# A fused decoder layer on eight cores: the order of the gate, the step size, the C rows, the cross-attention keys and the weight products is changed

**Profile.** The page is one execution under the profiler, slowest core; times in us unless marked ns, Lnnn a source line. Parts: engine busy times, 40 slices in busy tenths (PEclk is TensorE's granted clock), DMA queues, the critical chain, the costliest instruction groups (busy, mean ns, idle before and its releaser), DMA issues.

```text
span 65.6 us, 1302 instructions; the slowest of 8 cores (64.0 to 65.6 us)
## 1 busy us (share of the span) xinstructions
PE 59.3 (90%) x437; PEld 47.7 (73%) x437; DVE 41.4 (63%) x127; ACT 30.2 (46%) x94; POOL 28.2 (43%) x56
## 2 busy tenths in 40 slices
PE   4998999959999998689999999999999999999910
PEld 1386778748888885454778786686589999999900
DVE  4545986998999999887353745144346555455560
ACT  2565097689959793023536500432036334443200
POOL 4698929999989998300020000011003994000000
PEclk9999999999999999999999997579999999999999
DMA  0929959798999973600000000000000000000001
GB/s 0 141 62 275 198 58 248 215 368 292 357 292 236 302 200 113 237 0 0 0 10 0 0 0 0 0 0 0 0 0 10 0 0 0 0 0 0 0 0 40
DMA packets 3674, 6.00 MB, mean 91 GB/s; under 512 B 466, under 2 KB 1236, under 8 KB 3668
## 3 DMA queue, kind: packets, MB, share of 16 engines
q1 hardware_dynamic: 3524, 5.88, 34.8%
q10 hardware_dynamic: 144, 0.05, 0.3%
HBM read 5.86 MB, written 0.07 MB: 90 GB/s over the span
## 4 chain that ended last, share of the span: by engine, by line
PE 63%; DVE 17%; DMA 7%; issue 6%; POOL 2%; SPq 1%; DVEq 0%; POOLq 0%
PE bank L918 11%; PE bank L910 10%; DVE hs L1049 8%; PE bank L585 7%; DMA wm<-in_w_mamba_dram 7%; PE bank L690 4%; PE bank L812 3%; PE bank L829 2%; POOL hs L401 2%; PE bank L614 2%; PE bank L697 2%; DVE acc L1152 2%; PE bank L820 2%; DVE du L1030 1%; PE bank L606 1%
## 5 line engine op out<-in xcount | busy, mean ns | idle before, releaser
L918 PE MATMUL bank<-x4t,w 128*128 128x128 f32 x64 | 12.2, 278 | 0.0
L910 PE MATMUL bank<-w,hid 128*128 128x128 f32 x64 | 11.9, 276 | 0.0
L585 PE MATMUL bank<-idle 128*128 128x512 bf16 (+2 forms) x29 | 10.0, 441 | 1.0 <-POOL idle L333 1.0
L563 ACT ACTIVATE hid<-bank,cv 128x128 f32<-128x128 f32 x16 | 5.9, 368 | 10.0 <-PE bank L918 10.0
L918 PEld LDWEIGHTS bank<-x4t,w 128*128 128x128 f32 x64 | 9.6, 192 | 0.4 <-DVE x4t L1139 0.4
L1161 DVE TENSOR_SCALAR hid<-bank,cv 128x128 f32<-128x128 f32 x16 | 5.6, 350 | 6.4 <-PE bank L918 6.4
L1049 DVE TENSOR_TENSOR_SCAN hs<-dA,bank 128x512 f32<-128x512 f32 x8 | 9.3, 1204 | 0.3 <-ACT dA L484 0.3
L910 PEld LDWEIGHTS bank<-w,hid 128*128 128x128 f32 x64 | 9.5, 192 | 0.0
L484 ACT ACTIVATE dA<-bank,negA 128x126 f32<-128x126 f32 x32 | 8.6, 388 | 0.2 <-DVE bank L1032 0.2
L690 PE MATMUL bank<-diag_bn,du_t 128*128 128x256 f32 x28 | 7.3, 389 | 0.3 <-DVE du_t L1041 0.3
L585 PEld LDWEIGHTS bank<-idle 128*128 128x128 bf16 x29 | 3.5, 128 | 3.2 <-issue 1.7
(11 more groups left out here) (244 smaller groups left out, 113.3 us busy)
## 6 DMA issues: line engine op xcount, KB each, us to landing
w<-in_W_dram SPq DMA_DIRECT2D x1, 2048.0 KB, 13.2
b2b<-in_b_dram SPq DMA_DIRECT2D x1, 512.0 KB, 6.0
ws<-in_w_self_dram SPq DMA_DIRECT2D x1, 260.0 KB
wm<-in_w_mamba_dram SPq DMA_DIRECT2D x2, 128.0 KB, 4.5
wc<-in_w_cross_dram SPq DMA_DIRECT2D x1, 256.0 KB, 3.6
wm<-in_w_mamba_dram SPq DMA_DIRECT2D x1, 161.0 KB, 4.1
X<-in_x_dram SPq DMA_DIRECT2D x1, 64.0 KB, 2.3
CT<-in_ctx_t_dram SPq DMA_DIRECT2D x1, 64.0 KB, 4.0
```

Source lines behind the costliest of these rows:

```text
L563: nc.scalar.activation(hid[:, f % 8, :], p_hid[f % 4][:, 0:T], ACT.Relu, bias=col("b1", f)).then_inc(hid_even, 1)
L585: nc.tensor.matmul(dst[:, 0:n * P], idle[:, :].to_broadcast([P, P]), idle[:, :].to_broadcast([P, n * P]), start=True, stop=True)
L910: nc.tensor.matmul(p_exp[e % 3][:, 0:D], hid[:, f % 8, :], w2[:, f, :], start=(f % FT == 0), stop=(f % FT == FT - 1)).then_inc(exp_ps, 1)
L918: nc.tensor.matmul(p_hid[f % 4][:, 0:T], w1[:, f // FT, (f % FT) * P:(f % FT + 1) * P], x4t[:, :], start=True, stop=True).then_inc(hid_ps, 1)
```

**Old kernel.**

| | us |
|---|---|
| time, median of 3 (lowest, highest) | 67.22 (66.6, 67.44) |
| the profiled execution's own time | 67.69 |
| span of that execution, slowest core | 65.6 |
| spans of the eight cores | 64.0 to 65.6 |
| busy: PE, DVE, ACT, POOL | 59.3, 41.4, 30.2, 28.2 |

**Task.**

```python
# 1. a Mamba block on the normalised x
xp, z = split(x @ in_proj_w.T, 2)                 # 256 channels each
u = silu(causal_conv(xp, conv_w, 4 taps) + conv_b)
ssm = u @ x_proj_w.T                              # B (16), C (16), one raw step size
delta = clip(softplus(ssm[..., 32:] @ dt_proj_w.T + dt_proj_b), 0.001, 0.1)
state = exp(delta * A) * state + delta * B * u    # along 64 steps, 16 states per channel
y = sum_n(C_n * state_n) + u * D
y = layernorm(y) * norm_w + norm_b
x = x + (y * silu(z)) @ out_proj_w.T
# 2. cross-attention, 16 heads, block-causal mask, on a context of the same length
q, k, v = layernorm(x) @ Wq + bq, ctx @ Wk + bk, ctx @ Wv + bv
x = x + softmax(q k^T / sqrt(8), masked) v @ Wo + bo
# 3. self-attention with one head, then eight gated experts (128 -> 512 -> 128)
h = layernorm(x); h = h + attention(h); gates = softmax(h @ Wg + bg)
x = x + h + sum_e(gates_e * (relu(h @ W1_e + b1_e) @ W2_e + b2_e))
```

**Patch.** Six things are moved or done in another way:

- `z` is multiplied ahead of the convolution; its half `hz` is formed by ScalarE, not VectorE. The filler matmuls at "u" go from 10 to 8.
- The step size: exponential straight from PSUM with scale and bias by ScalarE, then the clamp by VectorE, then the log. Before, VectorE scaled and clamped first. `du` is formed in two halves, with the clamped `p_delta` between them.
- The split of C: VectorE rounds once, TensorE subtracts the rounded part in PSUM (`less`, a negative identity), ScalarE copies the next part, twice. C of pair 0 is made directly from `u` (`p_c0`), as B of pair 0 already was.
- D times u stands ahead of the injections without waiting for k; `p_gates` is fed later; spread(4) comes earlier.
- k and `wqc` are multiplied behind the last state; `kt` and `kx` follow there. The filler at "y" is gone. v goes behind the first injection.
- `wqkt` is multiplied where `wvt` and `fbias` were, these where `wqkt` was, and `wvo` behind the probabilities' transposes.

```diff
 # POOL: the last two diagonals of the convolution behind xnt; kx behind the last weighing
-            for k in range(TAPS):
-                diagonal(k)
+            diagonal(0)
+            diagonal(1)
             nc.gpsimd.tensor_tensor(xnt[:, :], xct[:, :], rsb[:, :], ALU.mult).then_inc(xnt_ready, 1)
+            diagonal(2)
+            diagonal(3)
...
             weigh_even(STEPS - 2)
+            pool.wait_ge(k_ready, 1)
+            for b in range(B):
+                last = nc.gpsimd.tensor_tensor(kx[:, b], ...)
+            last.then_inc(kx_ready, 1)
 # ACT
+            act.wait_ge(z_ps, 1)
+            nc.scalar.activation(tz[:, :, :], pz, ACT.Tanh, scale=0.5).then_inc(tanh_z, 1)
+            nc.scalar.activation(hz[:, :, :], pz, ACT.Copy, scale=0.5).then_inc(z_ready, 1)
             nc.scalar.activation(tu[:, 1, :], p_conv[:, 0:T], ACT.Tanh).then_inc(tanh_u, 1)
             nc.scalar.activation(tu[:, 0, :], ..., ACT.Tanh).then_inc(tanh_u, 1)
-            nc.scalar.activation(tz[:, :, :], ..., ACT.Tanh, scale=0.5).then_inc(tanh_z, 1)
             nc.scalar.preload_act_table_set("natural_log_exp_and_others")
+            for h in range(NH):
+                nc.scalar.activation(p_e[h][:, 0:T], p_dt[:, 0:T], ACT.Exp, bias=col("dt_b", h),
+                                     scale=dtc[:, h:h + 1]).then_inc(exp_dt, 1)
             for h in range(NH):
                 act.wait_ge(dt_clamped, h + 1)
-                nc.scalar.activation(de[:, h, :], de[:, h, :], ACT.Exp, bias=col("dt_b", h)).then_inc(exp_dt, 1)
-            for h in range(NH):
-                act.wait_ge(exp_dt, h + 1)
                 nc.scalar.activation(de[:, h, :], de[:, h, :], ACT.Ln, bias=one[:, :]).then_inc(ln_dt, 1)
+            act.wait_ge(less_ps, 1)
+            nc.scalar.activation(bc[32:64, :], p_ssm[0:32, 0:T], ACT.Copy).then_inc(split, 1)
...
             decays(0)
             decays(1)
-            copy_c(0)
+            act.wait_ge(c0_ps, 1)
+            nc.scalar.activation(Cs[:, 0], p_c0[:, 0:K * T], ACT.Copy).then_inc(cs_ready, 1)
+            act.wait_ge(less_ps, 2)
+            nc.scalar.activation(bc[64:96, :], p_ssm[0:32, 0:T], ACT.Copy).then_inc(split, 1)
             decays(2)
...
             act.wait_ge(wqc_ps, 1)
+            nc.scalar.activation(kt[:, :, :], ..., ACT.Identity, bias=col("x_bk")).then_inc(k_ready, 1)
             nc.scalar.activation(wqc[:, :], p_wqc, ACT.Copy).then_inc(wqc_ready, 1)
 # DVE
-            for h in range(NH):
-                nc.vector.tensor_scalar(de[:, h, :], p_dt[:, 0:T], dtc[:, h:h + 1], dtop[:, h:h + 1], ALU.mult,
-                                        ALU.min).then_inc(dt_clamped, 1)
             nc.vector.tensor_copy(b_t[:, :], p_bt[:, 0:N]).then_inc(bt_ready, 1)
+            for h in range(NH):
+                dve.wait_ge(exp_dt, h + 1)
+                nc.vector.tensor_scalar(de[:, h, :], p_e[h][:, 0:T], EXP_TOP, None, ALU.min).then_inc(dt_clamped, 1)
             dve.wait_ge(ssm_ps, 1)
-            nc.vector.tensor_copy(bc[0:32, :], p_ssm[0:32, 0:T]).then_inc(split_step, 1)
-            nc.vector.tensor_tensor(rem[32:64, :], p_ssm[0:32, 0:T], bc[0:32, :], ALU.subtract).then_inc(split_step, 1)
-            nc.vector.tensor_copy(bc[32:64, :], rem[32:64, :]).then_inc(split_step, 1)
-            nc.vector.tensor_tensor(bc[64:96, :], rem[32:64, :], bc[32:64, :], ALU.subtract).then_inc(split, 1)
+            nc.vector.tensor_copy(bc[0:32, :], p_ssm[0:32, 0:T]).then_inc(split, 1)
+            dve.wait_ge(ln_dt, 1)
+            times_dt(0)                       # du[:, h] = max(de[:, h], DT_MIN) * u[:, h]
             dve.wait_ge(ln_dt, 2)
-            nc.vector.scalar_tensor_tensor(out=du[:, :, :], in0=de[:, :, :], scalar=DT_MIN, in1=u[:, :, :], ...)
             nc.vector.tensor_scalar(p_delta, de[:, :, :], DT_MIN, None, ALU.max).then_inc(delta, 1)
+            times_dt(1)
 # PE
-            direct product of B, pair 0; k; v
-            pe.wait_ge(dt_clamped, NH)
-            pe.wait_ge(du_ready, 1)
+            direct(p_b0, 0, (0, 1)).then_inc(b0_ps, 1)
+            less_part(0)                      # p_ssm -= bc[0:32], on top of what the bank holds
+            direct(p_c0, N, (0,))
+            less_part(1)                      # p_ssm -= bc[32:64]
+            direct(p_c0, N, (1,)).then_inc(c0_ps, 1)
             for h in range(NH):
+                pe.wait_ge(du_ready, h + 1)
                 last = nc.tensor.transpose(p_dut[:, h * P:(h + 1) * P], du[:, h, :], ident[:, :])
+            D times u into p_y
...
             inject(1)
-            pe.wait_ge(split, 1)
+            v
+            pe.wait_ge(split, 3)
             spread(0)                         # now pair 1 alone
             inject(2)
             inject(3)
-            feed_gates()
             spread(2)
+            spread(4)
             inject(4)
...
             inject(6)
-            inject(7)
+            feed_gates()
             spread(6)
+            inject(7)
...
             add_state(STEPS - 2, (0, 1), last_one=True).then_inc(y_ps, 1)
+            nc.tensor.matmul(p_k[:, 0:T], xwk, CT[:, :, :], start=True, stop=True)
+            nc.tensor.matmul(p_wqc, cm[:, :], xwq, start=True, stop=True).then_inc(wqc_ps, 1)
-            keep_warm("y", bank[1])
...
-            nc.tensor.matmul(p_wvt, fwv, cm[:, :], start=True, stop=True)
-            nc.tensor.matmul(p_fbias, fwo, col("f_bv"), start=True, stop=True).then_inc(bias_ps, 1)
+            for i, w in enumerate((fwq, fwk)):
+                last = nc.tensor.matmul(p_wqkt[:, i * D:(i + 1) * D], w, cm[:, :], start=True, stop=True)
             scores of the four quarters
-            wqkt; wvo
+            wvt; fbias
...
             turn_probs(3)
+            pe.wait_ge(fbias_ready, 1)
+            nc.tensor.matmul(p_wvo, wvt[:, :], fwo, start=True, stop=True).then_inc(wvo_ps, 1)
             weigh_values(1)
```

More of the change, by code:

```diff
@@ L59, in decoder_layer @@
     ADD_AT = 11
-    WARM = {"x": 26, "rs": 2, "xu": 2, "u": 10, "y": 4, "gated": 6,
+    WARM = {"x": 26, "rs": 2, "xu": 2, "u": 8, "gated": 6,
             "q": 4, "ov": 14, "ot": 3, "x2": 2, "x2r": 10, "xs": 6, "fprobs": 8, "fpt": 8,
@@ L65, in decoder_layer @@
     DT_MIN, DT_MAX = 0.001, 0.1
-    DT_TOP = math.log(math.expm1(DT_MAX))
+    EXP_TOP = math.expm1(DT_MAX)
     MASKED = -1e30
@@ L101, in decoder_layer @@
         pick = sb("pick", [96, 2 * N], BF16)
+        less = sb("less", [64, 32], BF16)
         cm = sb("cm", [P, P])
@@ L204, in decoder_layer @@
         p_dtw, p_dt, p_bt, p_b0, p_dut = bank[4], bank[5], bank[6], bank[2], bank[5]
-        p_delta, p_k, p_v = bank[4][:, 0:NH * T], bank[7], bank[3][:, 0:B * D]
+        p_delta, p_k, p_v = bank[4][:, 0:NH * T], bank[0], bank[3][:, 0:B * D]
+        p_c0, p_e = bank[6], (bank[4], bank[1])
         p_c, p_dbu = (bank[0], bank[3]), [bank[i] for i in (1, 2, 5, 6)]
@@ L230, in decoder_layer @@
         rsb_ps, rsb_ready, z_ps, dtw_ps, dtc_ready = semaphores("rsb_ps rsb_ready z_ps dtw_ps dtc_ready")
[L231 to L246, removed]
@@ L254, in decoder_layer @@
[L254 to L258, removed]
+        halved, tanh_z, dt_clamped, exp_dt, ln_dt = semaphores("halved tanh_z dt_clamped exp_dt ln_dt")
@@ new lines, in decoder_layer @@
+        delta, decay, y_ps, y_ready, q_ps = semaphores("delta decay y_ps y_ready q_ps")
+        probs, probs_t, fv_ps, fv_ready, fneg = semaphores("probs probs_t fv_ps fv_ready fneg")
+        fprobs, hid_ps, exp_ps, hid_even, gexp = semaphores("fprobs hid_ps exp_ps hid_even gexp")
+        idle_ready, conv_ps, v_ps, bias_ps, tap_pool = semaphores("idle_ready conv_ps v_ps bias_ps tap_pool")
+        wvt_ready, wvo_ps, u_ready, dt_ps, wvo_ready = semaphores("wvt_ready wvo_ps u_ready dt_ps wvo_ready")
@@ new lines, in decoder_layer @@
+        ssm_ps, split, c_ps, norm_scaled, yt_ps = semaphores("ssm_ps split c_ps norm_scaled yt_ps")
+        gated, back_ps, x2t_ready, vx_ready, pt_dve = semaphores("gated back_ps x2t_ready vx_ready pt_dve")
+        scores, pv_ps, ov_ready, ov_t, ot_ready = semaphores("scores pv_ps ov_ready ov_t ot_ready")
+        cross_ps, fscores, fpn_ready, fp_t, fpt_ready = semaphores("cross_ps fscores fpn_ready fp_t fpt_ready")
+        fat_ps, x4t_ready, hid_odd, gate_ps, gate_ready = semaphores("fat_ps x4t_ready hid_odd gate_ps gate_ready")
@@ new lines, in decoder_layer @@
+        res_ps, dve_zeros, sz_step, cs_ready, weighted_pool = semaphores(
+            "res_ps dve_zeros sz_step cs_ready weighted_pool")
+        y_last_ready, stats, taps, state, centred = semaphores("y_last_ready stats taps state centred")
+        ones_ready, xu0_ready, recip, x2_ready, acc_first = semaphores("ones_ready xu0_ready recip x2_ready acc_first")
+        gmaxed, normed_3, heads_ready, x1_t, wqc_ready = semaphores("gmaxed normed_3 heads_ready x1_t wqc_ready")
+        q_raw_ready, rsb2_ps, qt_ready, neg_max, shift_ps = semaphores("q_raw_ready rsb2_ps qt_ready neg_max shift_ps")
@@ new lines, in decoder_layer @@
```

(167 more changed lines are left out.)

35 lines of the change are left out of this document (4 added, 31 removed).

**Forecast.** From u to the end of the states, the prediction took a chain of small operations, then VectorE, as the bound. Front -1.1, late keys +0.4 and weight products -0.2 gave -0.9, or 66.3 us, range 65.3 to 67.1.

**Effect.** New time over old: 0.9943, so faster.

The changed kernel takes 66.67 us (median of 20 executions, 66.51 to 67.62), the kernel before 67.30 in the same series: ratio 0.9943, 95% interval 0.9921 to 0.9965. That is 0.4 us less by the ratio and 0.6 by the medians, where 0.9 was forecast. The ratios leave out the executions that are over 1.5% above the fastest of their kernel or have one half of the chip over 1% longer at a lower clock.

The account below looks back on a forecast made before the run.

Parts of the forecast that it names:

- The front: From u to the first scan: earlier step size and du_t start the first scan near 13.85 instead of 14.97, -1.1 us.
- Whatever starts the first scan earlier moves the end of y by as much: From u to the end of the states: VectorE scans and weighs without a gap, so y gains the first scan's 1.1 us.
- TensorE fits below VectorE's pace: From u to the end of the states: TensorE's work, in the new order too, stays below VectorE's pace; no separate size.
- The late keys of the cross-attention: Behind y: kx is ready near 29.0, the bias scores hold TensorE until 29.9, x1 is ready at 29.5; +0.4 us.
- The weight products: Behind the scores: wqkt and wvo make room for shorter wvt and fbias, the four maxima then bind; -0.2 us.

**Why the prediction was wrong in its size.**

The main cause of the measured gain is TensorE's clock. In 52 of 64 executions of the kernel before, one core or more had a mean clock of 0.974. In the traces that is half clock (1.2 GHz) for 3.4 us behind the cross-attention's softmax. Such a core is about 1.0 us longer (65.2 us in the median against 64.2) and such an execution takes 67.28 us in the median; the changed kernel had one in 3 of 20. Without such a core both take 66.67 us. The exchange of the weight products (products of weights alone, for the second attention) did this: put alone into the kernel before, it gave 0.9936 (0.9908 to 0.9963), as much as the whole change (0.9943), with the loss of clock in 1 of 12 executions; taken out of the changed kernel, it left 0.9976 (0.9925 to 1.0028), with the loss in 7 of 12. All the rest of the change, taken together, added nothing that could be measured; its parts cancel, as below.

**The front, forecast at -1.1 us.** The step size came earlier as forecast: the clamped delta starts 1.25 us sooner behind the first projection. The step that failed is the next: du_t, the transposed product of step size and u from which the injections are made, was to be copied near 13.8 on the slowest core of the trace, against 14.63 before. It ended at 14.62 on the same core, and on core 0 of both kernels, counted from the first projection, 0.2 us sooner than before. The new direct products and subtractions of C stand on TensorE ahead of du's transposes, which started 0.92 us after du was ready. The first scan still gained 0.62 us where 1.1 was forecast, but the second waits for the injection made from du_t, and from the third scan on the gain was 0.36.

**"Whatever starts the first scan earlier moves the end of y by as much."** This failed. Of the 0.36 us left, POOL's last product of states and C lost 0.33, starting 0.48 us behind its scan instead of 0.15, and y came 0.02 earlier. With the keys put back ahead of POOL's products it started 0.15 behind again. With the transposes of du moved ahead of the rest of C, the first scan came 0.56 us earlier still and y 0.39 later: the first odd product waited 0.76 us for TensorE, which had itself stood idle for 0.60 us until du_t was copied. So the forecast that TensorE fits below VectorE's pace was wrong as well: in the changed kernel VectorE waited 0.62 us for the transposes and 0.17 for the second injection.

**The late keys of the cross-attention, forecast at +0.4 us.** Right in size and cause: x1's transpose stands behind the scores that wait for `kx`, and from y to it the path takes 3.01 us instead of 2.65. With the keys put back (and D times u moved with them) the kernel took 66.17 us instead of 66.67; the forecast did not have the 0.33 us that the same move cost on POOL.

**The weight products, forecast at -0.2 us by the path.** The sign was wrong. On the path they cost 0.07 us (9.70 to 9.77 from x1's transpose to x2, the output of the cross-attention), in both kernels they were tried in. What they brought, by the clock, the forecast had not looked for, though the profile before had it in view: PEclk read 7579 in four slices, and two cores were at 0.974.

The forecast sum was thus -0.9 on the path; the path became 0.40 us longer up to the experts and 0.28 up to its end. That the executions without a lost clock are nevertheless equal has a second part. Their longest core takes 64.6 us in the median before and 64.9 in the changed kernel, and the device time exceeds it by 2.04 us before and by 1.76 in the changed kernel (2.07 with only the weight products exchanged, 1.73 with only these in the old order). So something else in the change takes 0.3 us off what lies outside the spans. What it is was not tried and stays open; equal times here are two changes that happen to cancel.

The half clock's cause is shown as far as the order of these products; which of the three moves does it was not told apart. What in that order holds the clock is open. TensorE's busy share does not tell it: ahead of four of the five traced falls it reads 1.00 in each microsecond from 36 us on, ahead of the fifth 0.88 in the last one, and the order that kept the clock has such a microsecond of 0.88 too. The weight loads' busy time does not tell it either: from 36 to 38 us it reads 1.59 of 2 on a core that lost the clock and 1.73 on another core of the same execution that kept it. What the timelines show is where the work lies: `wvo`'s product starts 3.3 us behind x1's transpose in the old order and 6.6 in the new, and the clock falls 9.1 to 10.1 behind it. The Trainium skill ("TensorE: Matmul & The Clock Gate", "What's actually happening") states that a monitor of how busy TensorE was recently sets its clock to one of two levels. The traces agree on the levels, 0.50 and 1.00; a lack of work ahead of the fall they do not show, with the busy share at 0.88 or more.

**What to carry to other kernels.**

- When the slowest core sets the time, look at the clock and span of every core before pricing a change by the path: here two cores of eight were 1 us longer for a reason that was in no chain of waits, and an exchange of a few small products that made the path 0.07 us longer won 0.6%.
- Before moving work to an engine because another one is the limit, add up the engine's rows between the two points: TensorE took over part of the split of C and a direct product, and of the 1.25 us that the step size had gained 0.9 were gone by the third scan.
- Work that fills an engine's gap at the end of one stage must be ready for the next: the keys filled TensorE's gap behind the states and held the scores back by 0.5 us.

**What the runs showed that was not expected.**

- POOL's start behind a scan goes with where the instruction stands in its program: its last product of states and C starts 0.47 to 0.51 us behind the scan on every core of the three kernels traced with the keys behind it, and 0.14 to 0.15 on every core of the five traces with them ahead. The cause is not known.
- On the three cores of the kernel before whose traces show the loss of clock, it lasted 3.4 us each time and began 34.1 to 34.5 us behind the first projection; on two cores of the changed kernel with the old order of the weight products it lasted 3.4 us too and began at 34.7 and 35.8.
- On core 3 of the changed kernel VectorE's second product for u took 0.80 us, on core 2 0.32. On core 3 POOL's first product for silu(z) ran from 8.95 to 9.67 and u's from 9.02 to 9.82; on core 2 u's had ended at 8.67, before POOL's began at 8.79. The Trainium skill ("SBUF — State Buffer", "Who interferes with whom") states that a VectorE instruction with two SBUF inputs contends with a GpSimd instruction that reads SBUF; these rows agree.
